# A block of 16 chunks: the loop over chunks written out, the weights prepared between the first chunk's norms, token operations placed anew

## What was changed

Four things. The loop over chunks is written out, so that all counts in it are constants. x of the first chunk is loaded ahead of the constants and weights. The preparation of the weights is cut into pieces that stand inside the first chunk's norms (`turn_weights` behind `j0`, `center_weights` behind `c1`, `weights` behind `xh0`), while the cleared tiles are made first. And the table `AT` has new steps for most operations. Around it some waits that only the loop needed are gone.

```diff
@@ -23,28 +23,27 @@
 PICKS = 2 * 32 + E
 J = I // C
 RING = 2
-LOOP_START = 4
 
 AT = {
-    "c0": -32, "j0": -30, "sq0": -29, "x_in": -26, "rs0": -25, "xh0": -24, "d_rs0": -24, "x1": -22, "c1": -22,
-    "sq1": -22, "j1": -21, "rs1": -20, "d_rs1": -18, "xh1": -17, "xn": -17, "wa": -16, "dx": -16,
-    "mix_k": -15, "k": -15, "mix_v": -15, "mix_g": -15, "th_w": -14, "w2": -14, "mix_r": -14, "kks": -13,
-    "key": -12, "th_d": -12, "rk": -12, "val_tm": -11, "v": -11, "k2": -11, "cum": -11, "p": -10, "g1": -10,
-    "val": -9, "k_t": -9, "kk": -8, "a_t": -7, "val_sb": -7, "kki": -6, "r": -6, "rkb": -6, "d_rk": -5,
-    "rec": -5, "rkb_ps": -4, "r_t": -3, "b_t": -3, "bonus": -2, "g2": -2, "th_g": 0, "gate": 1, "bonus_b": 3,
-    "gj": 36, "gxh": 38, "x_res": 39, "gsq": 39, "gaff": 39, "grs": 40, "gg": 40, "wo": 41, "x2": 42,
-    "fc": 42, "fsq": 42, "x2x": 43, "fj": 45, "frs": 45, "fxh": 48, "xf": 49, "kf": 51,
-    "f1": (52, 53, 53, 55), "hid": (52, 54, 54, 56), "d_frs": 55, "f2": (56, 56, 57, 57), "y1": 58, "ec": 58,
-    "ej": 58, "d_ers": 60, "h": 61, "router": 61, "esq": 62, "ers": 62, "best": 62, "onehot": 63, "masks": 63,
-    "h_e": (64, 65, 66, 69), "pick": 65,
-    "moe": (66, 69, 69, 70, 71, 71, 72, 72, 73, 76, 76, 77, 78, 79, 79, 80), "pick_sb": 67, "y1b": 69,
-    "act": (72, 73, 78, 82), "mo": (81, 82, 83, 84), "lsq": 85, "y2": 85, "lj": 86, "lrs": 88, "lxh": 90,
-    "d_lrs": 91, "res": 91, "store": 92,
+    "c0": -32, "j0": -31, "sq0": -31, "rs0": -28, "x_in": -24, "xh0": -23, "x1": -22, "c1": -22, "sq1": -22,
+    "rs1": -22, "j1": -21, "xn": -19, "d_rs0": -18, "xh1": -17, "wa": -16, "dx": -16, "d_rs1": -15,
+    "mix_k": -15, "k": -15, "mix_g": -15, "th_w": -15, "mix_r": -15, "mix_v": -14, "w2": -14, "key": -14,
+    "th_d": -14, "rk": -14, "kks": -13, "val_tm": -11, "v": -11, "k2": -11, "cum": -10, "g1": -10,
+    "d_rk": -10, "p": -8, "val": -8, "k_t": -7, "kk": -7, "val_sb": -6, "r": -6, "kki": -5, "rkb": -5,
+    "rec": -4, "rkb_ps": -4, "r_t": -3, "b_t": -3, "a_t": -2, "g2": -2, "th_g": -1, "bonus": 0, "gate": 0,
+    "bonus_b": 23, "x_res": 34, "gj": 37, "gsq": 37, "grs": 38, "gxh": 39, "gaff": 39, "gg": 39, "wo": 41,
+    "x2": 42, "fsq": 42, "fc": 43, "x2x": 43, "frs": 44, "fj": 45, "xf": 46, "fxh": 48,
+    "hid": (50, 51, 53, 56), "kf": 51, "d_frs": 51, "f1": (52, 52, 53, 54), "f2": (55, 56, 57, 57),
+    "d_ers": 57, "y1": 58, "ec": 58, "ej": 58, "esq": 59, "h": 61, "router": 61, "ers": 62, "best": 62,
+    "onehot": 63, "masks": 63, "h_e": (65, 66, 69, 70), "pick": 66, "pick_sb": 66,
+    "moe": (68, 68, 70, 70, 70, 71, 71, 72, 73, 76, 76, 77, 78, 78, 79, 79), "act": (70, 71, 77, 77),
+    "y1b": 78, "mo": (80, 80, 81, 82), "lsq": 84, "y2": 85, "lrs": 85, "lj": 86, "d_lrs": 86, "store": 89,
+    "lxh": 91, "res": 91,
 }
 FIRST, LAST = -1, CHUNKS + 1
 DW = 64
 DECAY = float(np.exp(-0.5))
-CONSTS = 37
+TILES, MADE = 13, 28
...
-            for c in range(FIRST, LOOP_START):
-                iteration(Chunk(0, c))
-            loops = (CHUNKS - 1 - LOOP_START) // RING
-            with eng.Fori(LOOP_START, LOOP_START + RING * (loops - 1) + 1, RING) as first:
-                for n in range(RING):
-                    iteration(Chunk(first, n))
-            for c in range(LOOP_START + RING * loops, LAST + 1):
+            for c in range(FIRST, LAST + 1):
                 iteration(Chunk(0, c))
...
         def _(sp):
+            sp.dma_start(x_in[0][:], xT[:, 0:COLS]).then_inc(s["x_in"], 16)
             sp.dma_start(con[:], consts).then_inc(s["consts_in"], 16)
             sp.dma_start(vec[:], vecs).then_inc(s["consts_in"], 16)
             sp.dma_start(mat[:], mats).then_inc(s["w_in"], 16)
-            sp.wait_ge(s["consts_ready"], 1)
+            sp.wait_ge(s["tiles"], 1)
             for n in range(3):
-                sp.dma_start(b1_rows[32 * n:32 * n + E, :], b1_in).then_inc(s["w_in"], 16)
+                sp.dma_start(b1_rows[32 * n:32 * n + E, :], b1_in).then_inc(s["b1_in"], 16)
...
                 if at == AT["x_in"]:
-                    cols, last = c.cols(sp), settled(sp, (c + -1).count()) if c.has(1) else None
-                    sp.wait_ge(s["consts_in"], 32)
-                    if c.has(1):
-                        sp.wait_ge(s["c0"], last)
-                    sp.dma_start(x_in[c.slot][:], xT[:, cols]).then_inc(s["x_in"], 16)
+                    if c.has(1):
+                        sp.wait_ge(s["c0"], (c + -1).count())
+                        sp.dma_start(x_in[c.slot][:], xT[:, c.cols(sp)]).then_inc(s["x_in"], 16)
                 if at == AT["x_res"]:
-                    cols, last = c.cols(sp), settled(sp, (c + -1).count()) if c.has(1) else None
-                    sp.wait_ge(s["w_in"], 64)
-                    if c.has(1):
-                        sp.wait_ge(s["x2x"], last)
-                    sp.dma_start(x_res[c.slot][:], xT[:, cols]).then_inc(s["x_res"], 16)
+                    if c.has(1):
+                        sp.wait_ge(s["x2x"], (c + -1).count())
+                    sp.dma_start(x_res[c.slot][:], xT[:, c.cols(sp)]).then_inc(s["x_res"], 16)
...
             pe.wait_ge(s["consts_in"], 32)
-            pe.wait_ge(s["w_in"], 64)
-            pe.wait_ge(s["consts_ready"], CONSTS)
-            for j in range(J):
-                last = nc.tensor.transpose(fin_a[:, j * C:(j + 1) * C], w("Wo", j), k("ident"))
-            last.then_inc(s["wo_turned"], 1)
-            mm(fin_b[:, 0:1], k("center"), v("bo"), start=True, stop=True, skip_group_check=True)
-            mm(fin_b[:, 1:2], w("g2"), half_col[:], start=False, stop=True,
-               skip_group_check=True).then_inc(s["bo_c"], 1)
-            pe.wait_ge(s["wo_sb"], 1)
-            for j in range(J):
-                last = mm(fin_a[:, j * C:(j + 1) * C], wo_turned[:, j * C:(j + 1) * C], k("center"),
-                          start=(j == 0), stop=True, skip_group_check=True)
-            last.then_inc(s["wo_c"], 1)
-            pe.wait_ge(s["wo_sb"], 4)
-            nc.tensor.transpose(fin_b[:, 0:C], w("W_v"), k("ident")).then_inc(s["wv_turned"], 1)
-            pe.wait_ge(s["wv_sb"], 1)
-            mm(fin_b[:, C:2 * C], val_scan[:], k("center8"), start=True, stop=True,
-               skip_group_check=True).then_inc(s["wv_c"], 1)
-            pe.wait_ge(s["wv_sb"], 2)
+
+            def turn_weights():
+
+                pe.wait_ge(s["w_in"], 16)
+                for j in range(J):
+                    last = nc.tensor.transpose(fin_a[:, j * C:(j + 1) * C], w("Wo", j), k("ident"))
+                last.then_inc(s["wo_turned"], 1)
+                nc.tensor.transpose(mid_ps[:, 0:C], w("W_v"), k("ident")).then_inc(s["wv_turned"], 1)
+                mm(fin_b[:, 0:1], k("center"), v("bo"), start=True, stop=True, skip_group_check=True)
+                mm(fin_b[:, 1:2], w("g2"), half_col[:], start=False, stop=True,
+                   skip_group_check=True).then_inc(s["bo_c"], 1)
+
+            def center_weights():
+
+                pe.wait_ge(s["wo_sb"], 1)
+                for j in range(J):
+                    last = mm(fin_a[:, j * C:(j + 1) * C], wo_turned[:, j * C:(j + 1) * C], k("center"),
+                              start=(j == 0), stop=True, skip_group_check=True)
+                last.then_inc(s["wo_c"], 1)
+                pe.wait_ge(s["wv_sb"], 1)
+                mm(o_ps[:, 0:C], val_scan[:], k("center8"), start=True, stop=True).then_inc(s["wv_c"], 1)
...
                     sums(pre_b, 0, "mean32", sq_p, "j0")
+                    if not c.has(1):
+                        turn_weights()
                 if at == AT["c1"]:
                     pe.wait_ge(s["x1"], c.count())
                     one(pre_a[:], k("center"), x1[c.slot][:], "c1")
+                    if not c.has(1):
+                        center_weights()
                 if at == AT["j1"]:
                     pe.wait_ge(s["sq1"], c.count())
                     pe.wait_ge(s["ln0"], c.count())
                     sums(pre_b, 0, "mean32", sq_p, "j1")
                 if at == AT["wa"]:
+                    if not c.has(1):
+                        pe.wait_ge(s["made"], MADE)
                     pe.wait_ge(s["xn"], c.count())
                     pe.wait_ge(s["xh1"], c.count())
...
-            made = [0]
+            cleared, made = [0], [0]
+
+            def tile(op):
+
+                op.then_inc(s["tiles"], 1)
+                cleared[0] += 1
 
             def const(op):
 
-                op.then_inc(s["consts_ready"], 1)
+                op.then_inc(s["made"], 1)
                 made[0] += 1
-                dve.wait_ge(s["consts_ready"], made[0])
-
-            const(nc.vector.memset(b1_rows[:], 0.0))
+                dve.wait_ge(s["made"], made[0])
+
+            tile(nc.vector.memset(b1_rows[:], 0.0))
+            for value, to in eps.items():
+                tile(nc.vector.memset(to[:], value))
+            tile(nc.vector.memset(half_col[:], 0.5))
```

(96 more changed lines are left out.)

## The computation

```python
x = x + attn(layernorm(x))          # 16 heads of 8 channels
x = x + ffn(layernorm(x))

# attn: two norms, then per token the keys, values, decays and so on from xn
# and its shift by one token (k, v, r, w, a, g), and the scan over 512 tokens:
def step(state, inp):               # state: B x 16 heads x 8 x 8
    r_t, d_t, k_t, v_t, a_t, b_t = inp
    sa = jnp.einsum('bhij,bhj->bhi', state, a_t)
    state = state * d_t[:, :, None, :] + sa[..., None] * b_t[:, :, None, :] \
            + v_t[..., None] * k_t[:, :, None, :]
    return (state, jnp.einsum('bhij,bhj->bhi', state, r_t))
# then: norm by head, bonus, gate, x + (o * g) @ W_o, norm,
#       x + square(relu(kf @ W_ffn1)) @ W_ffn2
# ffn: logits = x @ W_router; h = gelu(x @ W1[e] + b1[e]) for the best of 4 experts;
#      layernorm(h @ Wo + bo + x)
```

## Where the time went without the edit

| | us |
|---|---|
| time, median of 3 runs | 1264.6 (1262.02 to 1268.36) |
| the profiled execution's time | 1268.38 |
| its span | 1266.6 |
| TensorE busy | 1074.9 (85%) |
| VectorE busy | 901.3 (71%) |
| ScalarE busy | 675.6 (53%) |
| GpSimd busy | 634.6 (50%) |
| mean granted TensorE clock | 0.919 |

### One profiled run, no edit

The page is one execution under the profiler, slowest core; times in us unless marked ns, Lnnn a source line. Parts: engine busy times, 40 slices in busy tenths (PEclk is TensorE's granted clock), DMA queues, the critical chain, the costliest instruction groups (busy, mean ns, idle before and its releaser), DMA issues.

```text
span 1266.6 us, 19821 instructions
## 1 busy us (share of the span) xinstructions
PE 1074.9 (85%) x5395; PEld 576.6 (46%) x5395; DVE 901.3 (71%) x2283; ACT 675.6 (53%) x1093; POOL 634.6 (50%) x885
## 2 busy tenths in 40 slices
PE   2567688989898998989798998989898989998856
PEld 1234345545455544545444454445544445453422
DVE  3268687787877786787778786887678787875220
ACT  1535374747465564747465564748365565734331
POOL 0055556565555555565556555565455566564100
PEclk9877788999998998999899988999699999989788
DMA  2101011111102120111102120111102121101000
GB/s 106 29 17 26 9 26 34 26 50 25 49 20 51 26 51 9 33 42 25 50 17 50 25 50 9 33 42 25 50 17 50 25 50 26 34 10 32 18 26 17
DMA packets 62738, 41.53 MB, mean 33 GB/s; under 512 B 7100, under 2 KB 56252, under 8 KB 62536
## 3 DMA queue, kind: packets, MB, share of 16 engines
q1 hardware_dynamic: 62664, 40.74, 13.1%
HBM read 11.35 MB, written 4.19 MB: 12 GB/s over the span
## 4 chain that ended last, share of the span: by engine, by line
PE 46%; DVE 17%; ACT 11%; issue 9%; SPq 8%; DMA 8%; DVEq 0%; POOL 0%; ACTq 0%
PE sa_ps L369 8%; SPq L268 8%; PE fin_b L518 6%; PE mid_ps L310 5%; PE pre_a L310 5%; DVE state L852 5%; PE fin_b L527 4%; PE fin_a L518 3%; DVE upd L848 3%; PE vb_ps L348 3%; DMA rs_m<-row_frs 3%; PE mid_ps L472 2%; PE pre_b L310 2%; DVE s_a L838 2%; DMA rs_f<-row_ers 2%
## 5 line engine op out<-in xcount | busy, mean ns | idle before, releaser
L1024 POOL TENSOR_TENSOR plus_kv<-state,kv 128x128 f32<-128x128 f32 x512 | 286.0, 559 | 460.6 <-DVE state L852 423.5
L369 PEld LDWEIGHTS sa_ps<-s_a,con 128*128 128x128 f32 x1024 | 187.8, 205 | 333.6 <-DVE s_a L838 268.3
L369 PE MATMUL sa_ps<-s_a,con 128*128 128x128 f32 x1024 | 241.3, 320 | 85.2 <-DVE s_a L838 83.9
L848 DVE TENSOR_TENSOR upd<-sa_ps,b_t 128x128 f32<-128x128 f32 x512 | 147.4, 288 | 150.2 <-PE sa_ps L369 146.9
L1016 POOL TENSOR_TENSOR s_r<-state,r_t 128x256 f32<-128x256 f32 x256 | 212.4, 830 | 1.3 <-DVE state L852 1.3
L852 DVE TENSOR_TENSOR state<-upd,plus_kv 128x128 f32<-128x128 f32 x512 | 184.2, 360 | 20.1 <-POOL plus_kv L1024 1.7
L838 DVE TENSOR_TENSOR s_a<-state,a_t 128x128 f32<-128x128 f32 x512 | 149.4, 292 | 17.8
L518 PE MATMUL fin_b<-h_e,mat 128*128 128x512 f32 x256 | 136.8, 642 | 1.6 <-ACT pick L737 1.6
L552 ACT ACT_TABLE_LOAD x101 | 129.6, 1283 | 2.0
L518 PE MATMUL fin_a<-h_e,mat 128*128 128x512 f32 x256 | 122.1, 593 | 0.0
L825 DVE TENSOR_TENSOR kv<-vb_ps,k_t 128x512 f32<-128x512 f32 x128 | 87.5, 684 | 1.0 <-PE vb_ps L348 1.0
(11 more groups left out here) (197 smaller groups left out, 1761.0 us busy)
## 6 DMA issues: line engine op xcount, KB each, us to landing
rs_p<-row_rs SPq DMA_DIRECT2D x128, 64.0 KB, 2.1
x_in<-xT SPq DMA_DIRECT2D x16, 256.0 KB, 2.9
rs_p<-row_rk SPq DMA_DIRECT2D x64, 64.0 KB, 2.4
x_res<-xT SPq DMA_DIRECT2D x16, 256.0 KB, 2.9
rs_m<-row_frs SPq DMA_DIRECT2D x64, 64.0 KB, 2.1
rs_f<-row_ers SPq DMA_DIRECT2D x64, 64.0 KB, 2.1
rs_f<-row_lrs SPq DMA_DIRECT2D x64, 64.0 KB, 2.1
outT<-res SPq DMA_DIRECT2D x16, 256.0 KB, 2.3
```

The costliest lines, as they stand in the source:

```text
L369: mm(sa_ps[:, 0:STATE], k("sum8"), s_a[:], start=True, stop=True).then_inc(s["sa"], 1)
L848: tt(ib(upd[:]), ib(sa_ps[:, 0:STATE]), over_i(b_t[c.slot][:, t * B:(t + 1) * B]), ALU.mult).then_inc(s["upd"], 1)
L1024: tt(plus_kv[:, (t % 2) * STATE:(t % 2 + 1) * STATE], st(t), kv[:, at:at + STATE], ALU.add).then_inc(s["plus_kv"], 1)
```

## Timing with the edit

Run time went down by 3.9%.

| | before | after |
|---|---|---|
| time, median of 4 runs, us | 1266.48 (1262.02 to 1268.49) | 1216.44 (1214.82 to 1218.18) |
| ratio, 95% interval | | 0.961 (0.9578 to 0.9642) |
| span of the profiled execution, us | 1266.6 | 1214.7 |
| TensorE busy, us | 1074.9 | 1043.4 |
| mean granted TensorE clock | 0.919 | 0.931 |

What follows compares the result with a forecast made beforehand. It took the unaccompanied start, VectorE carrying the scan, and TensorE, busy nine tenths of the middle, as limits. Gains of 15 (start), 11 (loop) and 8 (placement) sum to 34 us, giving 1231 us, within 1210 to 1248 us.

Steps and rivals of the forecast that it cites:

- the start: Before the first scan: x loaded first lets the first norm's matmul begin near 6 us, not 23.17; about 15 us gained.
- the loop: Loop over chunks: four returns each leave VectorE, which carries the scan, idle for 2.7 us; about 11 us gained.
- the placement: New order of operations in every chunk: 0.5 us a chunk gained, 8 us in all, called equally uncertain.
- The moved work: Centring matmuls and that of W_v, between the second norm's first matmul and its sums: priced at 2 us.
- longer code: Written-out chunks: no new wait expected, since chunks already written out show none like that at the loop's returns.
- The way to the other side: Scan: later `bonus` and `a_t` hold it 2 us more per chunk, 32 us in all, ending at 1271 us; slower: 0.04.

## Afterwards

### Why the prediction was right, and where it fell short

The forecast was 1231 us, within 1210 to 1248 us, faster: the 34 us of gain were to be 15 from the start, 11 from the loop and 8 from the placement. 1216.44 us was measured, 50 us less.

**The main cause.** Three gains, two of which add up. Start and written-out loop without the new table give 1236.13 us, 30 us of the 50; the new table on top of them gives the other 19.7 us (22 us, between 15 and 28, by the ratios to the kernel before). Alone, the new start took the kernel before to 1245.5 us (19 us less; 17, between 11 and 22, by the ratio), the written-out loop alone to 1250.58 us (14 us less; 13, between 9 and 17, by the ratio). The table alone in the kernel before was not run.

**The start, forecast at 15 us: right.** The first norm's matmul moved from 23.17 to 5.53 us, and the scan's first step from 66.97 to 50.86 us, which is 16.1 us. The moved work was priced at 2 us in front of the second norm's sums; it costs 0.9 us there, since part of the centring runs while ScalarE squares (19.51 to 20.11 us) and the rest is short. Nothing of it is seen given back: with the new start alone the kernel was 19 us faster (11 to 22 us by the ratio). What stood ahead of the scan was a chain with nothing beside it.

**The loop, forecast at 11 us: right, a little small.** It was sized by VectorE's 10.9 us of idle time at the four returns. 13 to 14 us were measured. The rest goes with the clock, for which the forecast had no term: behind a return at 480 us the granted clock was 0.58 over a further 7 us, behind two others 0.50, where the same place of a chunk without a return, and of the written-out kernel, shows 1.00 and 0.99; the scan's fourth step behind three of the four returns took 1.5 to 1.8 us more. In the two profiled executions the loop's ten chunks took 20 us less written out (706.2 and 686.1 us): 11.4 us less idle time of TensorE, and 8.7 us less busy time at a mean clock of 0.96 instead of 0.94. No chunk is slower for standing in a loop as such: those that don't start behind a return took, less the returns' waits, 68.1 to 69.5 us, written-out ones 67.8 to 69.9 us. That longer code brings no wait of its own held: VectorE waits on `issue` nowhere in the written-out kernel where the returns did.

**The placement, forecast at 8 us: the step that failed, in size.** "I put it at 0.5 us a chunk gained, 8 us in all" is the term that was mis-sized, and the forecast itself called it uncertain: that the sum came out within its range is owed to the range, not to this step. It measured 19.7 us (1236.13 us with the old table in the kernel after, 1216.44 us with the new). The kernel before showed where time might be found and the forecast didn't read it: VectorE, which carries the scan, stood idle for 16.6 us over 14 chunks at `lxh` (the product with the last norm's row) for the DMA of that row, and 5.6 us at `xh1` (the same in the second norm) for another. In the kernel after, VectorE's waits for DMAs and ScalarE over 14 chunks are 6.4 us; with the old table in it they are 41.4 us. They don't add up to the gain, as VectorE's waits for TensorE grew from 112.0 to 143.5 us at the same time.

The obvious reading, that the table's gain is the removal of that one wait, is wrong as well. With the last norm's logarithm alone moved two steps up in the kernel before, the wait for its DMA vanished, 16.6 us of it, but `h`, the same product in the next norm, now waited 15.3 us for its own DMA where it had waited 4.0 us, and the kernel gained 7 us (1257.28 us). Put back alone in the kernel after, the same entry cost 5 us (1221.47 us). So some 13 to 15 us of the table's gain come from its other entries together. TensorE's busy time fell by 19.7 us for the same matmuls with the new table, at an idle time that stayed near 170 us. A part of that fall goes with a higher granted clock in chunks 0 to 3 (0.81 against 0.76, 0.94 against 0.92); in chunks 4 to 13 the clock is 0.96 in both, and why TensorE's busy time falls there too, by 10 us, is open. Which entries make the rest is open as well: a table with its new entries ahead of the scan and its old ones behind took 1375.63 us, worse than either whole table, so it can't be divided in that way.

That ScalarE and VectorE work through their lists strictly in order is what the Trainium skill's page "PSUM — Partial Sum Buffer" says under "Engine vs sequencer instructions"; the trace agrees for VectorE, with the scan's `upd` standing behind `lxh` while that waits for its DMA, 1.20 us of it at 395.19 us in the kernel before.

**The way to the other side** supposed that `bonus` and `a_t`, placed up to five steps later, would hold the scan for 2 us a chunk. About half of that cost came, as a local one: a chunk's first two steps took 0.3 and 0.8 us more by their medians than with the old table, and VectorE waits there for TensorE, in the first one behind `bonus`. Later steps gave more back: the ten chunks that were the loop took 683.3 us, with the old table 689.3 us.

### What to carry to other kernels

- A chain that nothing runs beside, such as the work ahead of a first scan step, is priced well from its start times: 16.1 us moved in the trace, and the whole kernel kept it.
- Where one engine carries a chain step by step, add up its waits for DMAs and other engines chunk by chunk before sizing a new order of work; but expect a wait that is taken away alone to come back at the next transfer (16.6 us gone, 11.3 us back).
- Treat a placement table as one object until a split is shown to work. One entry was worth 5 to 7 us, the whole 20 us, and the old entries behind the scan among the new ones cost 139 us against the whole old table.

### What the runs showed of the hardware

- A return of the loop cost more than its idle time: 2.6 to 2.9 us in front of VectorE's next operation, and behind three of the four returns a granted clock of 0.50 to 0.58 over a further 7 us, in which the written-out kernel had 0.99 to 1.00.
- Writing out ten chunks doubled one instruction queue's packets (22 to 44 on the page), and VectorE, which carries the scan, waited on `issue` for no more than 0.2 us at a time in its chunks.
